# Another order of the work on four engines in the all-nodes stage of a graph network's last layer

**Trace summary.** One profiled execution on the slowest core, in us unless ns is written; L12 is line 12 of the kernel. 1 busy time (PEld: TensorE's weight loads), 2 busy tenths in 40 slices (PEclk: granted clock), 3 DMA queues, 4 the chain that ended last, 5 costly groups with the idle time before them and its releaser, 6 DMA issues. The chain is left out here.

```text
span 2742.0 us, 27152 instructions
## 1 busy us (share of the span) xinstructions
PE 1880.2 (69%) x5928; PEld 934.6 (34%) x5928; DVE 1975.4 (72%) x3542; ACT 986.5 (36%) x1677; POOL 1580.6 (58%) x1463
## 2 busy tenths in 40 slices
PE   2459999996666654426554226377878689999894
PEld 1324444443444422212221112134444233333332
DVE  6948777875888855645555767879997678887773
ACT  0000000000111123435453006566666466666662
POOL 3657666774555536657773213356664166777764
PEclk9969999998777766767876558799999799999997
DMA  2124444442222213311111433322232554555440
GB/s 71 27 77 122 122 132 133 118 135 65 49 48 49 48 34 113 115 51 25 25 25 18 128 125 117 93 57 84 84 83 61 123 133 128 136 137 147 135 135 24
DMA packets 154298, 242.29 MB, mean 88 GB/s; under 512 B 45017, under 2 KB 72900, under 8 KB 153381
## 3 DMA queue, kind: packets, MB, share of 16 engines
q1 hardware_dynamic: 111870, 203.58, 24.4%
q0 software_dynamic: 38400, 37.35, 7.2%
q10 hardware_dynamic: 3958, 0.63, 0.1%
HBM read 183.38 MB, written 66.71 MB: 91 GB/s over the span
## 5 line engine op out<-in xcount | busy, mean ns | idle before, releaser
L1148 POOL DMA_INDIRECT G<-ta,ST x400 | 395.0, 987 | 222.7 <-issue 113.5
L1033 PE MATMUL ps<-big,W0S 128*128 128x512 f32 x800 | 353.1, 595 | 7.5 <-DVE big L1073 7.5
L2245 POOL DMA_INDIRECT out_dram<-XG,SCT x200 | 237.1, 1185 | 124.5 <-issue 121.5
L890 ACT ACTIVATE SQ<-XC 128x512 f32<-128x512 f32 x100 | 63.0, 630 | 523.4 <-DVE XC L885 521.6
L970 POOL DMA_INDIRECT G<-in_x_dram,ST x200 | 198.5, 993 | 88.5 <-issue 64.7
L1033 PEld LDWEIGHTS ps<-big,W0S 128*128 128x128 f32 x800 | 149.0, 191 | 177.1 <-issue 169.2
L2238 POOL DMA_INDIRECT XD<-tb,ST x120 | 149.0, 1242 | 92.3 <-ACT ST L1142 56.3
L919 DVE TENSOR_TENSOR_SCAN S<-FL,CR,ps 64x512 f32<-64x512 bf16 x100 | 127.7, 1277 | 92.2 <-PE ps L1056 90.3
L72 ACT ACT_TABLE_LOAD x57 | 73.1, 1283 | 320.4 <-PEq L68 316.4
L1153 PE MATMUL ps<-ident,H 128*128 128x128 f32 x300 | 59.5, 332 | 187.1 <-DVE H L906 187.1
L978 POOL DMA_INDIRECT XG<-in_x_dram,ST x136 | 137.4, 1011 | 76.5 <-issue 46.9
(11 more groups left out here) (454 smaller groups left out, 4961.6 us busy)
## 6 DMA issues: line engine op xcount, KB each, us to landing
ta<-XD SPq DMA_DIRECT2D x50, 256.0 KB
Y<-XD SPq DMA_DIRECT2D x50, 256.0 KB, 2.4
W0S<-ew_d SPq DMA_DIRECT2D x25, 512.0 KB
TY<-rcnt_d SPq DMA_DIRECT2D x25, 512.0 KB
ta<-in_x_dram SPq DMA_DIRECT2D x25, 500.0 KB, 5.6
tb<-in_x_dram SPq DMA_DIRECT2D x25, 500.0 KB, 6.3
G<-in_x_dram SPq DMA_DIRECT2D x50, 224.0 KB
out_dram<-XG SPq DMA_DIRECT2D x50, 224.0 KB
```

The source lines that it names most:

```text
L1033: ins = nc.tensor.matmul(PS[2 + 2 * h + m][:], W0S[:, g, 2 * m:2 * m + 2, :].rearrange("p l o -> p (l o)"), MASKED[h][g], start=(g == 0), ...
L1148: nc.gpsimd.indirect_dma_start(G[k][:, c, :], None, table, bass.IndirectOffsetOnAxis(ap=ST[k][:, 0, c:c + 1], axis=0)).then_inc(sem(f"{nam ...
L2245: nc.gpsimd.indirect_dma_start(out, bass.IndirectOffsetOnAxis(ap=SCT[:, k, c:c + 1], axis=0), ROW[k][:, c, :], None, bounds_check=N - 1, o ...
```

**Old kernel.**

- time, median of three (lowest to highest): 2744.4 us (2743.8 to 2750.9)
- the profiled execution: its time, its span: 2743.7 us, 2742.0 us
- first to last blend of the stage (L2011, 50 units): 1795.6 to 2129.6 us
- busy from 1900 to 1950 us: PE / DVE / ACT / POOL: 40.2 / 47.6 / 32.1 / 32.9 us of 50
- granted TensorE clock in 1810 to 2132 us: 1.00
- mean of one on VectorE: row sums L2134, L2141: 0.68, 0.69 us
- centring L2136, the product with z L2186, reset L2151, output L2158: 0.73, 0.68, 0.73, 0.68 us
- on ScalarE: the copy of turned columns L2031, a sigmoid L2035 or L2039: 0.58, 0.68 us
- table load (L72 and L2077, one of each for every second unit): 1.28 us
- logarithms L2047 and exponentials L2050, two each for every second unit: 0.29, 0.20 us each
- on GpSimd: bias L2004, blend L2011, a gather's issue L2015: 1.28, 1.24, 1.09 us

**Task.**

```python
h = jnp.maximum(_layernorm(x, axis=-1), 0.0)
x = x + _L3_gnn_ref(h, edge_attr_4, node_vec, ...)

def _L3_gnn_ref(x, ...):
    m = x @ W
    ...
    out = jnp.concatenate([m, out], axis=-1) @ Wpost + bpost
    gi = out @ Wih + bih
    gh = x @ Whh + bhh
    ir, iz, i_n = jnp.split(gi, 3, axis=-1)
    hr, hz, h_n = jnp.split(gh, 3, axis=-1)
    r = jax.nn.sigmoid(ir + hr)
    z = jax.nn.sigmoid(iz + hz)
    n = jnp.tanh(i_n + r * h_n)
    return (1.0 - z) * n + z * x
```

**Patch.** On each engine the same operations stand in another order; none is added or removed. GpSimd does the blend of unit i ahead of the bias of unit i+6. TensorE does the gate products of unit i+1 ahead of the turn of unit i+2, and the wait for the tanh of unit i stands ahead of the fourth product alone, the wait for the z gate ahead of the third. ScalarE does both sigmoids, then the copy of the turned columns, then the roots (in every odd unit, for units i+3 and i+4), then the square, now of unit i+5. VectorE does the normalizing of unit i+2 ahead of h - n; the output, the sum of squares of unit i+4 and the centring of unit i+5 follow the reset.

```diff
@@ -2016,9 +2016,9 @@
                 for i in range(6):
                     biased(i, i // 2, i)
                 for i in range(UNITS):
+                    combine(i, i % 2)
                     if unit_exists(i + 6):
                         biased(i + 6, i // 2 + 3, (i + 6) % CYCLE)
-                    combine(i, i % 2)
                     for q in range(2 * i, 2 * i + 2):
                         if q < 8 * len(AHEAD):
                             ahead(q)
@@ -2053,13 +2053,12 @@
                     square(i, i % 2, i)
                 roots(0, 0)
                 roots(2, 2)
-                square(4, 0, 0)
                 ht(0, 0)
                 ht(1, 1)
                 nc.scalar.preload_act_table_set("sigmoid_and_others")
                 gate_r(0, 0)
                 gate_z(0, 0)
-                square(5, 1, 1)
+                square(4, 0, 0)
 
                 def body(i, n, j):
                     k = j % 2
@@ -2067,18 +2066,17 @@
                     if not (isinstance(i, int) and i < 2):
                         act.wait_ge(sem("d f"), i - 1)
                     nc.scalar.activation(ND[k], PS[7][:, 0:DW], ACT.Tanh, bias=col(C_DIN)).then_inc(sem("d n"), 1)
+                    if unit_exists(i + 1):
+                        gate_r(i + 1, 1 - k)
+                        gate_z(i + 1, 1 - k)
                     if unit_exists(i + 2):
                         ht(i + 2, (j + 2) % 4)
-                    if unit_exists(i + 1):
-                        gate_r(i + 1, 1 - k)
-                    if k == 0 and unit_exists(i + 4):
+                    if k == 1 and unit_exists(i + 3):
                         load_log_exp(act)
-                        roots(i + 4, j % 4)
+                        roots(i + 3, (j + 3) % 4)
                         nc.scalar.preload_act_table_set("sigmoid_and_others")
-                    if unit_exists(i + 1):
-                        gate_z(i + 1, 1 - k)
-                    if unit_exists(i + 6):
-                        square(i + 6, k, (j + 6) % 4)
+                    if unit_exists(i + 5):
+                        square(i + 5, 1 - k, (j + 5) % 4)
                 units(act, body)
 
             @block.tensor
@@ -2093,12 +2091,13 @@
 
                 def gates(i, j):
                     pe.wait_ge(sem("d ht"), i + 1)
+                    nc.tensor.matmul(PS[5][:, 0:DW], bd["dr"][:], HTD[j], start=True, stop=True).then_inc(sem("d gate r"), 1)
+                    nc.tensor.matmul(PS[6][:, 0:DW], bd["hn"][:], HTD[j], start=True, stop=True).then_inc(sem("d hn"), 1)
                     if not (isinstance(i, int) and i == 0):
                         pe.wait_ge(sem("d z"), i)
+                    nc.tensor.matmul(PS[4][:, 0:DW], bd["dz"][:], HTD[j], start=True, stop=True).then_inc(sem("d gate z"), 1)
+                    if not (isinstance(i, int) and i == 0):
                         pe.wait_ge(sem("d n"), i)
-                    nc.tensor.matmul(PS[5][:, 0:DW], bd["dr"][:], HTD[j], start=True, stop=True).then_inc(sem("d gate r"), 1)
-                    nc.tensor.matmul(PS[6][:, 0:DW], bd["hn"][:], HTD[j], start=True, stop=True).then_inc(sem("d hn"), 1)
-                    nc.tensor.matmul(PS[4][:, 0:DW], bd["dz"][:], HTD[j], start=True, stop=True).then_inc(sem("d gate z"), 1)
                     nc.tensor.matmul(PS[7][:, 0:DW], bd["din"][:], HTD[j], start=True, stop=False)
 
                 def finish(i):
@@ -2118,10 +2117,10 @@
 
                 def body(i, n, j):
                     finish(i)
+                    if unit_exists(i + 1):
+                        gates(i + 1, (j + 1) % 4)
                     if unit_exists(i + 2):
                         turn(i + 2, j % 2)
-                    if unit_exists(i + 1):
-                        gates(i + 1, (j + 1) % 4)
                     if began(i - 1):
                         back(i - 1, 1 - j % 2)
                 units(pe, body)
@@ -2164,19 +2163,12 @@
                 normal(0, 0, 0)
                 normal(1, 1, 1)
                 centre(4, 0, 4)
-                variance(4, 0, 0)
                 reset(0, 0)
-                normal(2, 0, 2)
-                centre(5, 1, 5)
 
                 def body(i, n, j):
                     k = j % 2
-                    if began(i - 2):
-                        output(i - 2, n - 1, k, (j + 6) % CYCLE)
-                    if unit_exists(i + 5):
-                        variance(i + 5, 1 - k, (j + 5) % 4)
-                    if unit_exists(i + 3):
-                        normal(i + 3, 1 - k, (j + 3) % 4)
+                    if unit_exists(i + 2):
+                        normal(i + 2, k, (j + 2) % 4)
                     dve.wait_ge(sem("d n"), i + 1)
                     if not (isinstance(i, int) and i < 2):
                         dve.wait_ge(sem("d f"), i - 1)
@@ -2186,8 +2178,12 @@
                     nc.vector.tensor_tensor(FD0[k], FD0[k], ZD[k], ALU.mult).then_inc(sem("d z(h - n)"), 1)
                     if unit_exists(i + 1):
                         reset(i + 1, 1 - k)
-                    if unit_exists(i + 6):
-                        centre(i + 6, (j + 6) % 4, (j + 6) % CYCLE)
+                    if began(i - 2):
+                        output(i - 2, n - 1, k, (j + 6) % CYCLE)
+                    if unit_exists(i + 4):
+                        variance(i + 4, k, j % 4)
+                    if unit_exists(i + 5):
+                        centre(i + 5, (j + 5) % 4, (j + 5) % CYCLE)
                 units(dve, body)
                 output(UNITS - 2, UNITS // 2 - 1, 0, (UNITS - 2) % CYCLE)
                 output(UNITS - 1, UNITS // 2 - 1, 1, (UNITS - 1) % CYCLE)
```

**Effect.** Run time stayed within half a per cent, down by 0.4%.

The changed kernel takes 2733.2 us (median of 8 runs, 2729.8 to 2736.2) against 2744.1 us before (8 runs, 2736.2 to 2750.9): 0.996 of the time, 95% interval 0.9949 to 0.9971, 11 us less. The forecast was 26 us less.

A forecast was written before the change was run, and what follows sets the result against it. The prediction took VectorE to bound the stage at 6.82 us per unit; 6.0 us without roots and 6.6 with them gave a mean of 6.3, 26 us less over 50 units: 2718 us, range 2692 to 2736 us.

The forecast's parts named there:

- VectorE bounds the stage: All 50 units: VectorE's operations need 5.39 us of 6.82 us per unit; the rest is mostly holds behind GpSimd's bias.
- h - n and the normalizing lose about 0.7 us each: On VectorE: both operations, no longer beside GpSimd's bias, were each to get about 0.7 us shorter.
- That gain is on the path: In the stage's 50 units: 26 us saved, all of it on the path, as the stage ends in a barrier.
- A unit without roots takes 6.0 us: ScalarE's square and tanh, 1.29 us, beside VectorE's normalizing, 0.68 us: 0.6 us of stall, 6.0 us per unit.
- A unit with roots takes 6.6 us: ScalarE bounds it: copy 2.2 us after the tanh, 0.58 us; table loads and small ones, 3.3 us; square: 6.6 us.
- The sum: Over the stage: a mean of 6.3 us per unit, 0.5 us under 6.82, so 26 us over 50 units.
- The strongest way to the other side: ScalarE's roots push each late tanh out: 8.2 us with roots, mean 7.1, kernel 2759 us; slower by over 0.3%: 0.08.

**Why the prediction was right in direction and wrong in size.**

**What was measured and its main cause.** The kernel got 11 us faster (2744.1 to 2733.2 us, ratio 0.996) where 26 us were forecast. The stage is 50 units, and in every second one ScalarE takes roots between two table loads. From tanh to tanh, a unit without roots takes 5.96 us in the changed kernel instead of 6.97, and a unit with roots 7.40 us instead of 7.05. The second is the main cause of the small gain. The change moved VectorE's output behind the reset. The turn back of the result on TensorE uses a single bank and can't start before that output has read it; it stands ahead of the finish and all four gate products in TensorE's fixed list. So TensorE idled there for up to 1.30 us, 26.8 us in 200 us; ahead of the units with roots the sigmoid of z and the copy of the turned columns came late, and with them the two table loads and the next tanh. With a second bank for the turn back, and nothing else changed, units with roots took 6.76 us and the kernel 2711.1 us, 29 us under the 2740.5 us of the kernel before beside it.

**VectorE bounds the stage (half right).** It bounded the units without roots. They took 6.97 us, with one normalizing of 2.30 us behind GpSimd's bias; without its 1.62 us of hold that is 5.35 us, close to the 5.39 us that the prediction read as VectorE's need. Near the stage's end, with nothing held, such units took 5.72 us, and the tanh waited 0.23 us for TensorE's finish in one of them. Units with roots took 7.05 us with h - n held to 2.03 us, and 7.07 us near the stage's end with h - n at 0.67: there the tanh, the copy, a wait of 0.78 us for TensorE, a sigmoid, two table loads with the small operations between, the other sigmoid and the square filled ScalarE's time, and the hold cost nothing. The prediction took a mean over both kinds (6.82 us) and put most of its excess over 5.39 us down to VectorE being held.

**h - n and the normalizing lose about 0.7 us each (right).** They fell from 1.42 and 1.43 us on average to 0.68 us each. The centring, which now meets the bias, rose only from 0.73 to 0.78. The row sums beside GpSimd's bias kept 0.68 us, and so did the output beside the blend. The rule that the Trainium skill gives on its page "SBUF — State Buffer", in the section "Who interferes with whom", is that a VectorE instruction with two SBUF inputs contends with a GpSimd instruction that reads SBUF, and that one with at most one such input doesn't. By that rule, the traces agree, with 1.73 against 0.68 us for the normalizing beside the blend, and 0.68 us kept by the sums and by the output, which reads a bank.

**That gain is on the path (wrong as a cause).** In the new lists it isn't. With GpSimd's old order put back into the changed kernel, the normalizing was held to 1.73 us, and the kernel took 2728.9 us (0.9953 of before, 0.9935 to 0.9971) with the same 5.96 and 7.40 us per unit; VectorE only waited less for the tanh, 11.3 instead of 38.5 us in 200. With GpSimd's new order put alone into the kernel before, h - n fell to 0.67 us, and the kernel became slower, 2764.6 us, since the centring then stood 44.1 us in 200 for a bias that came behind the blend. What shortened the units without roots is the new lists of VectorE, ScalarE and TensorE together; which of the three does most was not separated. In the kernel before the rows put the hold on the path of the units without roots alone: 6.97 us with it, 5.72 us near the stage's end without it. The new lists make room for it.

**A unit without roots takes 6.0 us: centring, then square and tanh, with only the normalizing beside them (right).** Measured 5.96 us, with VectorE idle 0.66 us ahead of h - n and 0.6 forecast.

**A unit with roots takes 6.6 us, as the copy begins 2.2 us after the tanh (this is the step that failed).** It began 2.92 us after it, and the unit took 7.40 us. A copy at 2.2 us needs TensorE to have made the first three products when the tanh ends, and to stand ready for the fourth. TensorE was late for that, as it had waited for VectorE's output at the turn back, a wait that the prediction's sum doesn't have. With that wait gone the copy came at 2.28 us and the unit took 6.76. Of the 0.16 us that are left, 0.1 is an error of addition: the prediction's own terms, 2.2 + 0.58 + 3.3 + 0.62, give 6.7 us and not 6.6, and with 6.7 its gain would have been 24 us instead of 26.

**The sum.** Forecast was a mean of 6.3 us. The two kinds give (5.96 + 7.40) / 2 = 6.68 us, against 7.01 before: 0.33 us for each of some 41 units, or 13.5 us. The last eight units gave 1 us back: 49.0 us where they took 48.0. The first blend came 28.3 us after the first bias instead of 30.4, but the four units behind it took 28.2 us instead of 27.4, so that the start gave nothing on balance. In the profiled execution three units with roots took 8.6 to 8.8 us, and the unit ahead of each 6.3 or 6.4 us, as TensorE's clock fell to half; that cost another 5 us there (see below). Its span was 8 us shorter than before.

**The strongest way to the other side (roots that push each tanh out, 8.2 us per such unit, the kernel slower at 2759 us).** The kernel didn't get slower, but for the units with roots the direction was the right one: they grew by 0.35 us over before, where the forecast had them shrink. They reached 8.34 us, and the kernel 2749.3 us, when in the changed kernel TensorE's turn of the rows was put back ahead of the gate products, where it waits for a normalizing that itself waits for the roots.

**What to carry to other kernels.**

When engines run fixed lists, a moved step must be followed to every engine that waits for it, and from there to what stands behind the waiter in its own list: a single bank between the output and the turn back cost 0.64 us in nearly every unit with roots, some 14 us in the stage, where the change as it stands brought 11; a second bank gave it back. Take a bound from units of one kind, not from a mean over two kinds that different engines bound. An operation that got shorter is worth time only if nothing is waited for behind it: look at the idle field of the row that waits next, and if it grew by as much, the gain has moved, not arrived.

**What the runs showed of the hardware that was not expected.**

A hold between GpSimd and VectorE passes on. In the kernel before, a VectorE operation with two inputs in SBUF that was held ended 0.55 us after the bias did (h - n at 1907.56, the bias at 1907.01). With the bias ahead of the blend in the changed kernel, the blend began at 1905.96, 0.17 us after the centring, and took 1.70 us instead of 1.24; the normalizing that began behind it at 1906.48 took 1.73 instead of 0.68. The bias ended at 1906.01, the centring 0.55 us later at 1906.56, the blend 1.10 us later at 1907.66 and the normalizing 0.55 us later at 1908.21, each a little less than its own length after the one before, as if it had waited for it. The Trainium skill's page "SBUF — State Buffer" says in the section "SBUF: two separate sides" that whichever starts first, a VectorE instruction with two SBUF inputs or a GpSimd instruction that reads SBUF, has the shared ports for the whole instruction, and that the other is blocked. By that rule, these rows agree, but by their recorded starts the rows of the kernel before don't, and there the measurement decides: h - n began at 1905.53, 0.20 us ahead of the bias, and was the one that was held, to 2.03 us, while the bias kept 1.28. It was so in 38 units. A gather's issue was under way on GpSimd when each of these began, though the normalizing beside such an issue with no bias behind it kept 0.68 us. Why the later one won was not settled.

In the changed kernel TensorE's granted clock fell to half, 1.2 of 2.4 GHz, three times inside the stage, where it was 1.00 from 1810 to 2132 us before. These are windows of the changed kernel (stretch, its length, busy time and count of PE, PEld, DVE, ACT and POOL, the granted clock, then share and rate of transfers):

```profile
1885.00:1890.00 5.00, 3.17 (x13) 1.65 (x12) 3.44 (x6) 3.13 (x6) 2.72 (x3) 0.95 0.30 92
1890.00:1892.00 2.00, 2.00 (x5) 1.01 (x5) 1.72 (x3) 0.63 (x1) 1.84 (x2) 0.50 0.08 9
1892.00:1894.00 2.00, 2.00 (x5) 0.84 (x4) 1.13 (x2) 1.29 (x2) 0.94 (x1) 0.78 0.75 238
```

The finish at 1890.14 took 1.88 us for its two passes instead of 1.00, the unit in which it stands 6.30 us instead of 5.96, and the one behind it 8.75 us instead of 7.40. TensorE had been idle for the usual 1.30 us ahead of the turn back just before it fell, no longer than in units where the clock stayed. It stayed at 1.00 from 1860 to 2050 us with two banks for the turn back, where TensorE's longest wait in that stretch was 1.0 us, and from 1810 to 2100 us with GpSimd's old order in the changed kernel, where that wait of 1.30 us was there again. In the kernel before with GpSimd's new order alone it fell 13 times between 1800 and 2100 us, once behind a wait of TensorE of 2.18 us. What sets it off was not settled.
